# Expert stage of a gated cross-attention block: four buffers of weighted rows, and staging copies issued by ScalarE

### What is the reference?

```python
x = x + tanh(g_xattn) * xattn(layernorm(x), ctx)      # x: 32 x 112 x 256, ctx: 32 x 375 x 256
h = layernorm(x)
# attention of 16 heads of 8, then a router with the top 2 of 8 experts
probs = softmax(mla_out @ router_w + router_b)
topw, topi = top_k(probs, 2)                           # weights normed to a sum of 1
h1 = gelu(mla_out @ w1[e] + b1[e])                     # 256 -> 512
h2 = h1 @ w2[e] + b2[e]                                # 512 -> 256
x = x + tanh(g_ffn) * (h + 0.3 * sum(weight_e * h2_e)) # the two experts of each row
```

### What does the change do?

The weighted rows `yt` get four buffers (YR) in place of two, with one semaphore for each. The semaphore counts at which the low plane may be read are worked out for four. The staging copies of tiles 8 and up are issued by ScalarE behind the gelus of eight tiles before, without a wait of their own; those of tiles 0 to 3 (ScalarE) and 4 to 7 (the sync queue) stay. ScalarE copies for one tile more than there are, whose expert comes from a table longer by one entry.

```diff
+YR = 4
-        yt = free2[:, 2 * D:4 * D].rearrange("p (a n) -> p a n", a=2)
+        yt = free2[:, 2 * D:2 * D + YR * D].rearrange("p (a n) -> p a n", a=YR)
-        s_ysc = [sem("s_ysc0"), sem("s_ysc1")]
+        s_ysc = [sem(f"s_ysc{k}") for k in range(YR)]
 # sync queue
             def stage_expert(t, u):
                 e = sp.value_load(...)
-                if not (isinstance(t, int) and t < WR):
-                    n0 = held(sp, t - WR + 1)
-                    sp.wait_ge(s_started, 1)
-                    sp.wait_ge(s_h1, n0)
                 nc.sync.dma_start(w1s[:, u % WR:u % WR + 1, :], w1f[:, bass.ds(e, 1), :]).then_inc(s_w1s[u % WR], 16)
             def load_tile(t, u):
...
-                    n1 = held(sp, 8 * (t - XR - u % 2) + 16)
+                    n1 = held(sp, 4 * (t - XR - u % YR) + 16)
...
-                    sp.wait_ge(s_ysc[u % 2], n1)
+                    sp.wait_ge(s_ysc[u % YR], n1)
...
             with sp.Fori(XR, NT // XR * XR - XR + 1, XR) as t:
                 for k in range(XR):
-                    stage_expert(t + k, k)
                     load_tile(t + k, k)
             for t in range(NT // XR * XR, NT):
-                stage_expert(t, t % XR)
                 load_tile(t, t % XR)
...
-            for u in range(2):
+            for u in range(YR):
                 sp.wait_ge(s_ysc[u], done[u])
...
-            for u in range(2):
-                sp.wait_ge(s_ysc[u], 16 * ((NT + 1 - u) // 2))
+            for u in range(YR):
+                sp.wait_ge(s_ysc[u], 16 * ((NT + YR - 1 - u) // YR))
+            sp.wait_ge(s_w1s[NT % WR], 16 * (NT // WR + 1))
 # ScalarE, behind the four gelus of tile t
                     last.then_inc(s_hT_sb, 1)
+                    if not (isinstance(t, int) and t + WR > NT):
+                        w = t + WR
+                        e = act.value_load(table_e[0:1, w:w + 1] if isinstance(w, int) else table_e[0:1, bass.ds(w, 1)],
+                                           min_val=0, max_val=E - 1)
+                        nc.scalar.dma_start(w1s[:, par:par + 1, :], w1f[:, bass.ds(e, 1), :]).then_inc(s_w1s[par], 16)
 # VectorE
+                y1 = (par - 1) % YR
...
-                    if not (isinstance(t, int) and t < 3):
-                        dve.wait_ge(s_ysc[v1], 8 * (t - 1 - v1))
+                    if not (isinstance(t, int) and t < YR + 1):
+                        dve.wait_ge(s_ysc[y1], 4 * (t - 1 - y1))
                     dve.wait_ge(s_yb, pos(t))
-                    v.tensor_scalar(yt[:, v1, :], yb[:, v1, :], xt[:, q2, C_W:C_W + 1], None, ALU.mult).then_inc(s_yt, 1)
+                    v.tensor_scalar(yt[:, y1, :], yb[:, v1, :], xt[:, q2, C_W:C_W + 1], None, ALU.mult).then_inc(s_yt, 1)
 # GpSimd
                     g.indirect_dma_start(y_d[:, :], ...,
-                                         yt[:, v1, :], None, bounds_check=2 * T - 1,
-                                         oob_is_err=False).then_inc(s_ysc[v1], 16)
+                                         yt[:, y1, :], None, bounds_check=2 * T - 1,
+                                         oob_is_err=False).then_inc(s_ysc[y1], 16)
```

More of the change, by code:

```diff
@@ L46 @@
 C_STEP = C_K + T // TILE
-C_N = C_STEP + 2
+C_PART = C_STEP + 2
+C_N = C_PART + YR
 def constants():
@@ L62, in constants @@
     c[:, C_STEP:C_STEP + 2] = [T, -T]
+    c[:, C_PART:C_PART + YR] = (YR - 1 - np.arange(YR)) / YR - (YR - 1) / (2 * YR)
     c[:, C_J:C_J + NT] = np.arange(NT)
@@ L239, in flamingo_block @@
         tile_c = sb("tile_c", [128, 2])
-        table_e = sb("table_e", [1, NT], I32)
+        table_e = sb("table_e", [1, NT + 1], I32)
         table_r = sb("table_r", [1, NT], I32)
-        table_s = sb("table_s", [1, 2], I32)
-        part_t = sb("part_t", [1, 4])
+        table_s = sb("table_s", [1, YR], I32)
+        part_t = sb("part_t", [1, 4, YR])
         xt = free3[:, 0:XR * ROW].rearrange("p (a n) -> p a n", a=XR)
@@ L515, in _ @@
                 for k in range(XR):
-                    stage_expert(t + k, k)
                     load_tile(t + k, k)
             for t in range(NT // XR * XR, NT):
-                stage_expert(t, t % XR)
                 load_tile(t, t % XR)
-            sp.wait_ge(s_seven, 2)
+            sp.wait_ge(s_seven, 1)
             sp.wait_ge(s_vpb, B)
@@ L527, in _ @@
             sp.wait_ge(s_b1T, 1)
-            done = [sp.value_load(table_s[0:1, u:u + 1], min_val=16 * (T // TILE // 2), max_val=16 * ((NT + 1) // 2)) for u in range(2)]
+            done = [sp.value_load(table_s[0:1, u:u + 1], min_val=16 * (T // TILE // YR), max_val=16 * ((NT + YR - 1) // YR)) for u in range(YR)]
             sp.wait_ge(s_started, 1)
-            for u in range(2):
+            for u in range(YR):
                 sp.wait_ge(s_ysc[u], done[u])
@@ L1535, in _ @@
             dve.wait_ge(s_turn, 1)
-            v.tensor_copy(table_e[:], pa[0:1, 0, 0:NT]).then_inc(s_table, 1)
+            v.tensor_copy(table_e[:], pa[0:1, 0, 0:NT + 1]).then_inc(s_table, 1)
             v.tensor_scalar(table_r[:], pa[0:1, 0, 128:128 + NT], end[0:1, 0:1], None, ALU.add).then_inc(s_table, 1)
             dve.wait_ge(s_ends, 1)
-            v.tensor_scalar(part_t[:, 0:1], ends[0:1, E - 2:E - 1], 0.5, -0.25, ALU.mult, ALU.add).then_inc(s_half, 1)
+            v.tensor_scalar(part_t[:, 0, 0:1], ends[0:1, E - 2:E - 1], 1.0 / YR, None, ALU.mult).then_inc(s_half, 1)
             dve.wait_ge(s_half, 1)
-            v.tensor_scalar(part_t[:, 1:2], part_t[:, 0:1], float(2 ** 23), None, ALU.add).then_inc(s_half, 1)
+            v.tensor_scalar(part_t[:, 1, :], con[0:1, C_PART:C_PART + YR], part_t[:, 0, 0:1], None, ALU.add).then_inc(s_half, 1)
             dve.wait_ge(s_half, 2)
-            v.tensor_scalar(part_t[:, 2:3], part_t[:, 1:2], -float(2 ** 23), None, ALU.add).then_inc(s_half, 1)
+            v.tensor_scalar(part_t[:, 2, :], part_t[:, 1, :], float(2 ** 23), None, ALU.add).then_inc(s_half, 1)
             dve.wait_ge(s_half, 3)
-            v.tensor_tensor(part_t[:, 3:4], ends[0:1, E - 2:E - 1], part_t[:, 2:3], ALU.subtract).then_inc(s_half, 1)
-            v.tensor_scalar(table_s[:, 1:2], part_t[:, 2:3], 16.0, None, ALU.mult).then_inc(s_seven, 1)
+            v.tensor_scalar(part_t[:, 3, :], part_t[:, 2, :], -float(2 ** 23), None, ALU.add).then_inc(s_half, 1)
             dve.wait_ge(s_half, 4)
-            v.tensor_scalar(table_s[:, 0:1], part_t[:, 3:4], 16.0, None, ALU.mult).then_inc(s_seven, 1)
+            v.tensor_scalar(table_s[:], part_t[:, 3, :], 16.0, None, ALU.mult).then_inc(s_seven, 1)
             dve.wait_ge(s_bias, 3)
```

### Where does the old version spend its time?

One profiled execution on the slowest core, in us unless ns is written; L12 is line 12 of the kernel. 1 busy time (PEld: TensorE's weight loads), 2 busy tenths in 40 slices (PEclk: granted clock), 3 DMA queues, 4 the chain that ended last, 5 costly groups with the idle time before them and its releaser, 6 DMA issues.

```text
span 712.6 us, 20127 instructions
## 1 busy us (share of the span) xinstructions
PE 651.0 (91%) x5705; PEld 583.5 (82%) x5706; DVE 483.4 (68%) x1621; ACT 411.4 (58%) x1029; POOL 379.3 (53%) x583
## 2 busy tenths in 40 slices
PE   1999999999999999999999999979799999999920
PEld 1899998899899989998998899844699999999820
DVE  4257888888888888888888888795243433333356
ACT  1367777777777777777777777634244444343300
POOL 2355767766676667676767676653133333333320
PEclk9999999999999999999999999999899999999975
DMA  6255611211121111111111110043544444444589
GB/s 189 97 197 176 241 37 43 63 35 38 38 63 35 38 42 58 35 41 44 53 35 41 46 51 14 15 91 58 171 162 160 163 158 166 154 157 158 183 239 330
DMA packets 57797, 73.25 MB, mean 103 GB/s; under 512 B 7845, under 2 KB 40483, under 8 KB 57635
## 3 DMA queue, kind: packets, MB, share of 16 engines
q1 hardware_dynamic: 40114, 46.41, 21.1%
q10 hardware_dynamic: 12576, 15.35, 6.5%
q0 software_dynamic: 5072, 11.08, 4.7%
HBM read 39.43 MB, written 17.78 MB: 80 GB/s over the span
## 4 chain that ended last, share of the span: by engine, by line
PE 89%; DMA 5%; issue 2%; ACT 1%; DVE 1%; ACTq 1%; POOL 1%; SPq 0%; POOLq 0%; DVEq 0%
PE sc L959 15%; PE pa L596 10%; PE pa L946 8%; PE sc L666 6%; PE pm L702 6%; PE pm L733 6%; PE pm L556 5%; PE pm L710 4%; PE pa L750 4%; PE sc L573 4%; PE pa L641 3%; PE pa L639 3%; PE pa L640 3%; DMA w<-y_d 3%; PE pm L712 2%; PE pa L638 2%
## 5 line engine op out<-in xcount | busy, mean ns | idle before, releaser
L1160 ACT ACTIVATE pT<-pa,b1T 128x128 f32<-128x128 f32 x252 | 72.1, 368 | 107.6 <-PE pa L946 107.5
L1730 POOL DMA_INDIRECT y_d<-vp,kpT x63 | 62.0, 983 | 125.2 <-DVE vp L1575 119.0
L959 PE MATMUL sc<-w,pT 128*128 x504 | 119.4, 380 | 0.7 <-ACT pT L1160 0.5
L959 PEld LDWEIGHTS sc<-w,pT 128*128 128x128 f32 x504 | 91.1, 191 | 11.0 <-issue 1.1
L1570 DVE TENSOR_TENSOR vp<-sc,b 128x256 f32<-128x256 f32 x63 | 26.8, 425 | 96.6 <-PE sc L959 96.6
L1666 POOL TENSOR_SCALAR kx_lo<-k_lo,con 128x112 fp32r<-128x112 f32 x124 | 68.5, 565 | 8.3 <-DVE k_lo L1319 7.2
L946 PEld LDWEIGHTS pa<-pT,w 128*128 128x128 f32 x504 | 67.6, 196 | 4.8 <-issue 1.7
L1657 POOL DMA_INDIRECT rows_d<-row,slots x56 | 55.5, 992 | 29.7 <-issue 24.8
L946 PE MATMUL pa<-pT,w 128*128 128x128 f32 x504 | 68.4, 280 | 1.0 <-DVE pT L1566 0.6
L1239 DVE TENSOR_TENSOR pT<-sc,mx 112x896 f32<-112x896 f32 x60 | 65.5, 1092 | 2.9
L1232 DVE TENSOR_REDUCE mx<-sc 112x8 f32<-112x896 f32 x60 | 64.9, 1082 | 0.5
(11 more groups left out here) (287 smaller groups left out, 1652.9 us busy)
## 6 DMA issues: line engine op xcount, KB each, us to landing
w<-w SPq DMA_DIRECT2D x59, 256.0 KB, 2.4
ctx_in<-in_ctx SPq DMA_DIRECT2D x32, 375.0 KB, 3.1
w<-in_w ACTq DMA_DIRECT2D x4, 2048.0 KB, 10.5
kpT<-rows_d SPq DMA_DIRECT2D x63, 65.0 KB, 1.9
xs<-in_x SPq DMA_DIRECT2D x32, 112.0 KB, 2.0
w<-y_d SPq DMA_DIRECT2D x16, 224.0 KB, 4.6
out<-xb ACTq DMA_DIRECT2D x16, 224.0 KB, 4.5
rows_d<-zrow SPq DMA_DIRECT2D x8, 260.0 KB, 4.7
```

The source lines that it names most:

```text
L959: last = mm(pt[:, v1, 0:D], hT[:, v1, f, :], w2[:, bass.ds(e, 1), f, :].rearrange("p o f -> p (o f)"), start=f == 0, stop=f == FC - 1)
L1160: last = a(hT[:, v, f, :], pa[:, v, f * TILE:(f + 1) * TILE], ACT.Gelu, bias=b1T[:, bass.ds(e, 1), f:f + 1].rearrange("p o f -> p (o f)"))
```

### How fast was the old version?

| what | value |
|---|---|
| time, median of 3 runs | 712.02 us (711.64 to 716.87) |
| the profiled execution | 714.42 us, span 712.6 us, granted TensorE clock 0.977 |
| TensorE busy, whole span | 651.0 us (91%) |
| TensorE busy, 620 to 640 us | 20.00 of 20.00 us |
| TensorE busy, 660 to 680 us | 18.47 of 20.00 us |
| mean busy share of the 16 DMA engines, 640 to 660, 680 to 700 us | 0.49, 0.90 |
| scatters of `y_d` (L1730), each on GpSimd | 983 ns |

### Faster or slower?

Change in run time: -0.56%.

The change takes 709.45 us (median of 15 runs, 706.82 to 711.43) against 712.55 us for the kernel before in the same comparison (15 runs). The ratio, taken over all 15 runs of each, is 0.9944 with a 95% interval of 0.9933 to 0.9956: 4.0 us faster, with 3.1 to 4.8 us as the interval. The two medians alone lie 3.1 us apart. The profiled execution has a span of 708.0 us against 712.6.

A forecast was written before the change was run, and what follows sets the result against it. TensorE was taken to bound the expert stage at 2.73 us a tile, so gains come only where it waits and in the tail: 1.4 + 0.9 + 1.4 = 3.7 us, giving 708.3 us, range 704.5 to 713.5.

The forecast's parts named there:

- three parts: Whole kernel's gain: 1.4 us TensorE's stall, 0.9 us last weighting's wait, 1.4 us earlier high reads, 3.7 us together.
- TensorE's stall near the end: Expert stage's end: TensorE's waits for a row load and a delayed gelu, about 1.4 us, should go.
- the 0.52 us: Near the expert stage's end: TensorE's wait of 0.52 us, taken as for a gelu delayed by the late row load.
- The wait of the last weighting: Tail behind TensorE: with two buffers it waits 0.97 us for an earlier scatter; 0.9 us go.
- The time from the last scatter to the high reads: Tail: 5.1 us from last weighting's end to high reads; 1 to 2 us estimated to go.
- should be done by then: Tail: low reads, sent earlier, should be done by the last scatters, with which they shared the DMA engines.
- The high reads to the end: Kernel's end: high reads and result stores take what they took, about 24 us, so the gain arrives whole.
- ScalarE's instruction queue: Expert stage, each tile: two register loads, their register work and one issue take 2.3 us, under 2.73: nothing lost.
- The way to slower: ScalarE's issue waits until gelus are done: tile about 3.0 us, time about 725 us; slower by over 1%: 0.12.

### Why was the prediction right?

The main cause: in the kernel before, the sync queue's program for one tile (a row load, a staging copy, two register loads, their waits) took 2.84 us and TensorE's tile 2.73 us. The row loads' lead (from a row load's issue to the transpose that reads it) shrank from 10 us at tile 6 to under 3 at tile 58, TensorE then lost 2.3 us, and the low reads (the reads of the lower half of `y_d`), which stand behind the last row load in that queue, left at 672.1 us. With the copies issued by ScalarE the lead stays at 9 us, the low reads leave at 665.7 us, and the kernel is 4.0 us faster (ratio 0.9944). That program length is the cause was shown from both sides: made shorter by two waits and their register work, with the copies still on the sync queue, the kernel took 0.9965 of the time; made longer by one unused register load a tile, it took 31 us more. The four buffers supply the rest: with the copies moved but two buffers kept, the ratio was 0.9970 (0.9958 to 0.9983), clear of the 0.9944 (0.9933 to 0.9956) of the whole change.

Point by point:

- Forecast: 708.3 us, 3.7 us faster, within 1%. Measured: 709.45 us, 4.0 us faster by the ratio (3.1 us between the medians). That the total came so close is partly luck: of its three parts one was 0.9 us too small, two were 0.4 us too large together, and they are not independent.
- TensorE's stall near the end, forecast at 1.4 us, was 2.3 us (first to last transpose 171.9 us before, 169.6 after). I had added only the idle times that the timeline prints in brackets, 0.82 and 0.52. The four tile intervals there took 13.19 us where 10.92 is the clear pace; some of a stall hides inside the matmuls' modelled busy time and under "issue". This is the term that was mis-sized most. About 1.8 of the 2.3 us follow on one row load, that of tile 61, which took 4.0 us to land where the median is 1.9.
- One reading in that term was wrong in its cause: that the 0.52 us were a wait for a gelu that the late row load delayed. The gelus of 670.75 us started 2.73 us after those before them, and the matmuls of 672.28 us read the gelus that had ended at 669.16. What stood in front of them was TensorE's own register load for the second layer, which comes behind the wait for the row load: it starts at 671.43 us, and with its register work and its check it is done at 672.0. It still follows on the late row load, so it belongs in the sum.
- The wait of the last weighting (VectorE's multiplication by the row's weight, ahead of the last scatter), forecast at 0.9 us for the four buffers, came to 0.7 us (last transpose to last scatter 9.1 to 8.4 us). But here a step failed that the sum did not show: I took it to reach the end by itself. With the four buffers alone the time did not move (1.0002, interval 0.9990 to 1.0014): the last scatter started 0.6 us earlier and landed 0.6 us later, with low reads still leaving beside it.
- The time from the last scatter to the high reads (the reads of the upper half of `y_d`), estimated to get 1 to 2 us shorter, got 1.2 us shorter (4.2 to 3.0 us). With the low reads held back to about their old place against TensorE it was 4.4 us again, and the ratio 0.9965 beside 0.9943 for the change on the same chip (six runs of each, and the intervals overlap a little). That the low reads "should be done by then" was wrong, though: the last of them leaves only 0.5 us before the last scatter and lands 3.2 us later, when the scatter lands too. They are issued by then, not done.
- The sum treated the parts as independent, and they are not. With the copies moved but two buffers, the ratio is 0.9970: the earlier low reads slow the scatters, four weightings wait 5.9 us in all, and the last scatter starts 1.8 us later behind the last transpose than with four buffers. So the buffers pay where the low reads come early: alone they gave nothing (1.0002), beside the moved copies 0.9944 in place of 0.9970. That the early low reads pay in full only with the buffers is argued from these waits; no run held the low reads with two buffers.
- The high reads to the end, forecast at 24 us unchanged: 24.3 before, 24.8 after.
- ScalarE's instruction queue, forecast at 2.3 us a tile (the terms add up to 2.24), under 2.73: it held. The copy's issue ends 1.65 us after the first gelu starts, the register work for the next tile is done at 2.4 us, and the next gelus wait for TensorE 1.58 us as before. The way to slower, an issue that stands until the gelus are done and then lets the loop grow past TensorE's tile, did not come: issues start as early as 0.97 us after the first gelu, before the gelus end at 1.14, and the gelus keep their 2.73 us spacing.

The Trainium skill says in DMA: Bandwidth & Descriptors, section "Issuing engines are not separate DMA queues", that issuing from several engines saves only the sequencer's issue time, which is usually small beside the DMA. The runs agree that this is what is saved: the DMA engines' work did not shrink (busy share 0.47 before and 0.51 after, 520 to 660 us). But small beside the DMA was not small in effect here: 0.1 us of program a tile beyond TensorE's adds up over 54 tiles and used up most of the lead.

### What carries over to other kernels?

Where one queue feeds a pipeline, compare the length of its program per tile with the bottleneck's tile, and tabulate the lead of its issues over their use: a lead that shrinks steadily is a stall to come, even if the bottleneck is fully busy for most of the stage. Removing waits and register work from that program may do as much as moving an issue to another engine with spare sequencer time. When work is moved earlier, ask which transfers it will now meet, and whether the buffers between let them be late.

### What did the runs show of the hardware?

- One further register load with its checks cost the sync queue 0.57 us a tile (pace 2.84 to 3.41 us), twice the 0.27 us of the load instruction itself. The Trainium skill, in DMA: Bandwidth & Descriptors, section "Latency and other measured facts", gives about 600 ns as the floor of a `tensor_load`. The step as a whole agrees with it; the instruction itself, at 0.27 us, is shorter, and there the measurement decides.
- In the kernel before, the sync queue's step over its loop's end took 3.2 to 3.3 us in place of mostly 2.6 to 2.9, each eighth tile; a pace read from a few tiles in the middle hides it.
- From the last scatter's start to the first high read it was 2.3 to 3.0 us when no low read was still to leave, and 4.2, 4.4, 4.5, 4.5 and 4.8 us with 2, 2, 3, 4 and 5 of them (224 KB each). Only the kernel whose low reads were held back by a wait (4.4 us) was a test of this order; the other kernels just agree with it.
